# One-hots of five tiles by three stride-zero comparisons in a graph network's edge loop

### What is the reference?

```python
def reference(x, src, dst, edge_attr_64, ...):     # x 1024x128, 32768 edges, 64 features an edge
    h = relu(layernorm(x))
    # layer 0: a message for every edge, summed at both of its ends
    m = mlp3(concat([h[src], h[dst], edge_attr_64], axis=1))            # 320 -> 256 -> 256 -> 128
    summed = segment_sum(m, src, 1024) + segment_sum(m, dst, 1024)
    x = x + mlp3(concat([h, summed, attention(h)], axis=1))
    # layer 1: graph convolution over the same edges and loops
    h = relu(layernorm(x))
    deg = segment_sum(ones, col, n); dinv = rsqrt(deg)                  # col: dst and the loops
    out = segment_sum((dinv[row] * dinv[col])[:, None] * (h @ W)[row], col, n) + b
    return x + gelu(out)
```

### What was edited?

The ten comparisons of five tiles become three. First `columns` copies the five numbers `low` and the five numbers `key - base` of the half window into a small F16 buffer `five`. Then one `tensor_tensor` compares the iota, repeated over five tiles by a stride of zero, with the five numbers, each repeated over 128 columns by a stride of zero; two more do the same for `oh_key`, over two and three tiles. `oh_key` loses its padding (three parts of 86 columns in 88) and has 256 columns a tile. The additional window at the end keeps the old way (`one_hot`). In the group, the two copies stand where the first two pairs stood, `oh_low` of all five where the third stood, and the two `oh_key` comparisons where the fourth and the fifth stood.

```diff
-        oh_key = sb("oh_key", [P, HOT, VT, KR, KP], BF16)
+        oh_key = sb("oh_key", [P, HOT, VT, WK], BF16)
+        five = sb("five", [P, HOT, 2, 2, VT // 2], F16)
...
-                    mm = nc.tensor.matmul(bank[2][:, 0:KR * KN], oh_low[:, w % HOT, j, :], oh_key[:, w % HOT, j, :, 0:KN],
+                    mm = nc.tensor.matmul(bank[2][:, 0:WK], oh_low[:, w % HOT, j, :], oh_key[:, w % HOT, j, :],
...
                 if makes:
-                    tile0 = window_tile(i + 2)
-                    one_hots(i + 2, tile0, b, (0, 1))
+                    columns(i + 2, window_tile(i + 2), b)
                 if past:
                     incidence(g - 1, 1)
                 if nxt:
                     add_pairs(g + 1, 1 - b, i + b)
                 if makes:
-                    one_hots(i + 2, tile0, b, (2,))
+                    hot_low(i + 2, b)
...
                 if makes:
-                    one_hots(i + 2, tile0, b, (3,))
+                    hot_key(i + 2, b, 0, 2)
                 if nxt:
                     low_first(g + 1, 1 - b, 1)
                 if makes:
-                    one_hots(i + 2, tile0, b, (4,))
+                    hot_key(i + 2, b, 2, 3)
...
-            def one_hots(w, tile0, half, tiles):
-
-                if tiles[0] == 0:
+            def columns(w, tile0, half):
+
+                cols = bass.ds(tile0 + half * (VT // 2), VT // 2)
+                nc.vector.tensor_copy(five[:, w % HOT, half, 0, :], low_f[:, cols])
+                nc.vector.tensor_scalar(five[:, w % HOT, half, 1, :], key_f[:, cols], minus_base[:, bass.ds(w, 1)], None,
+                                        ALU.add).then_inc(five_ready, 1)
+
+            def hot_low(w, half):
+
+                dve.wait_ge(five_ready, 2 * w + half + 1)
+                if half == 0:
                     wait(dve, w_psum, w - 1)
-                base = minus_base[:, bass.ds(w, 1)]
-                for t in tiles:
-                    j = half * (VT // 2) + t
-                    hot = one_hot(w % HOT, j, tile0 + j, base)
-                    if t == VT // 2 - 1:
-                        hot.then_inc(w_hot, 1)
+                tiles = slice(half * (VT // 2), (half + 1) * (VT // 2))
+                nc.vector.tensor_tensor(oh_low[:, w % HOT, tiles, :],
+                                        iota_h[:, 0:P].unsqueeze(1).broadcast_to([P, VT // 2, P]),
+                                        five[:, w % HOT, half, 0, :].unsqueeze(2).broadcast_to([P, VT // 2, P]),
+                                        ALU.is_equal)
+
+            def hot_key(w, half, first, count):
+
+                tiles = slice(first, first + count)
+                j = half * (VT // 2) + first
+                hot = nc.vector.tensor_tensor(
+                    oh_key[:, w % HOT, j:j + count, :],
+                    iota_h[:, 0:WK].unsqueeze(1).broadcast_to([P, count, WK]),
+                    five[:, w % HOT, half, 1, tiles].unsqueeze(2).broadcast_to([P, count, WK]), ALU.is_equal)
+                if first + count == VT // 2:
+                    hot.then_inc(w_hot, 1)
```

More of the change, by code:

```diff
@@ L45, in gnn_preln_kernel @@
     WK = WD * NC
-    KR, KN, KP = 3, 86, 88
     MORE = NW * -(-TILES // VT)
@@ L188, in gnn_preln_kernel @@
         x1_sb = tab_all[:, KH * N + N:KH * N + 2 * N].rearrange("p (c d) -> p c d", c=NC)
-        tail_sb = oh_key[:, :, :, :, :].rearrange("p h t r n -> p (h t r n)").bitcast(F32)
+        tail_sb = oh_key[:, :, :, :].rearrange("p h t n -> p (h t n)").bitcast(F32)
         y_sb = tail_sb[:, 0:N].rearrange("p (c d) -> p c d", c=NC)
@@ L236, in gnn_preln_kernel @@
         w_hot = sem("w_hot")
+        five_ready = sem("five_ready")
         w_psum = sem("w_psum")
@@ L596, in more_windows @@
                     for j in range(VT):
-                        mm = nc.tensor.matmul(bank[2][:, 0:KR * KN], oh_low[:, 0, j, :], oh_key[:, 0, j, :, 0:KN],
+                        mm = nc.tensor.matmul(bank[2][:, 0:WK], oh_low[:, 0, j, :], oh_key[:, 0, j, :],
                                               start=(j == 0), stop=(j == VT - 1), skip_group_check=True)
@@ L963, in one_hot @@
                 nc.vector.tensor_scalar(oh_low[:, slot, j, :], iota_h[:, 0:P], low_f[:, bass.ds(tile, 1)], None, ALU.is_equal)
-                return nc.vector.tensor_scalar(oh_key[:, slot, j, :, 0:KN],
-                                               iota_h[:, 0:KR * KN].rearrange("p (r n) -> p r n", r=KR), key_f[:, bass.ds(tile, 1)], base,
+                return nc.vector.tensor_scalar(oh_key[:, slot, j, :], iota_h[:, 0:WK], key_f[:, bass.ds(tile, 1)], base,
                                                ALU.subtract, ALU.is_equal)
-            def one_hots(w, tile0, half, tiles):
-                if tiles[0] == 0:
-                    wait(dve, w_psum, w - 1)
-                base = minus_base[:, bass.ds(w, 1)]
-                for t in tiles:
-                    j = half * (VT // 2) + t
-                    hot = one_hot(w % HOT, j, tile0 + j, base)
-                    if t == VT // 2 - 1:
-                        hot.then_inc(w_hot, 1)
+            def columns(w, tile0, half):
[3 more added lines that the diff above has]
+                                        ALU.add).then_inc(five_ready, 1)
@@ L1094, in _ @@
             tile0 = window_tile(0)
[L1095 to L1098, removed]
+            for w, halves in ((0, (0, 1)), (1, (0,))):
+                tile0 = window_tile(w)
+                for half in halves:
+                    columns(w, tile0, half)
+                    hot_low(w, half)
+                    hot_key(w, half, 0, VT // 2)
             dve.wait_ge(pick_psum, 1)
```

### What does the profiler show before the change?

The page is one execution under the profiler, slowest core; times in us unless marked ns, Lnnn a source line. Parts: engine busy times, 40 slices in busy tenths (PEclk is TensorE's granted clock), DMA queues, the critical chain, the costliest instruction groups (busy, mean ns, idle before and its releaser), DMA issues.

```text
span 936.0 us, 13327 instructions
## 1 busy us (share of the span) xinstructions
PE 811.3 (87%) x4262; PEld 627.5 (67%) x4262; DVE 632.3 (68%) x1449; ACT 483.9 (52%) x649; POOL 607.2 (65%) x532
## 2 busy tenths in 40 slices
PE   5947989797989988989797998889799897998897
PEld 3525768575767866767675876668577675776667
DVE  5636768685867865867685775768677585865744
ACT  3205646465637745646464654556556564656441
POOL 3176767677667876877777787477777777775000
PEclk9966999999999997989899999799999999898999
DMA  4233333333333332333333233233333333332000
GB/s 135 96 118 100 110 95 102 110 97 110 90 112 96 104 118 86 116 95 104 109 97 107 90 112 117 72 100 108 107 113 103 112 97 101 93 116 74 1 1 23
DMA packets 42311, 90.02 MB, mean 96 GB/s; under 512 B 11009, under 2 KB 17666, under 8 KB 42242
## 3 DMA queue, kind: packets, MB, share of 16 engines
q0 software_dynamic: 24576, 67.14, 24.4%
q1 hardware_dynamic: 17666, 22.03, 7.6%
HBM read 86.51 MB, written 2.62 MB: 95 GB/s over the span
## 4 chain that ended last, share of the span: by engine, by line
PE 57%; another core or an unknown queue 20%; ACT 14%; issue 6%; DVE 1%; DMA 0%; DVEq 0%; SPq 0%; ACTq 0%
PE bank L575 16%; PE bank L554 13%; PE bank L564 12%; ACT dist L756 9%; PE bank L542 3%; PE bank L536 3%; ACT h_hi L744 2%; ACT h_sb L750 2%; PE bank L585 2%; PE bank L703 2%; ACT m_hi L763 1%; PE bank L662 1%; PE bank L496 1%; PE bank L516 0%
## 5 line engine op out<-in xcount | busy, mean ns | idle before, releaser
L418 POOL DMA_INDIRECT tab_sb<-table_a,ends_i x256 | 307.3, 1200 | 164.3 <-issue 68.6
L422 POOL DMA_INDIRECT tab_sb<-table_b,ends_i x256 | 289.8, 1132 | 78.2 <-issue 78.2
L915 DVE TENSOR_SCALAR inc<-dist,half_gap,times 128x1024 fp32r<-128x1024 f16 x256 | 210.4, 822 | 149.2 <-ACT dist L756 131.8
L756 ACT ACTIVATE dist<-iota_h,neg_mid 128x1024 f16<-128x1024 f16 x256 | 293.5, 1148 | 0.0
L750 ACT ACTIVATE h_sb<-bank,b_sb 128x512 f32<-128x512 f32 x128 | 87.4, 683 | 265.1 <-PE bank L554 134.5
L564 PE MATMUL bank<-w_sb,h_sb 128*128 128x128 f32 x1024 | 148.0, 306 | 56.6 <-ACT h_sb L750 54.1
L564 PEld LDWEIGHTS bank<-w_sb,h_sb 128*128 128x128 f32 x1024 | 139.2, 218 | 63.9 <-ACT h_sb L750 61.6
L575 PE MATMUL bank<-inc,m_hi 128*128 128x512 f32 x512 | 174.3, 422 | 0.3 <-DVE inc L915 0.3
L575 PE MATMUL bank<-inc,m_lo 128*128 128x512 f32 x512 | 161.6, 397 | 0.8 <-issue 0.8
L542 PEld LDWEIGHTS bank<-ident,tab_sb 128*128 128x128 f32 x512 | 60.4, 144 | 108.2 <-DVE tab_sb L955 50.2
L964 DVE TENSOR_SCALAR oh_key<-iota_h,key_f,minus_base 128x258 bf16<-128x258 f16 x330 | 132.2, 401 | 0.0
(11 more groups left out here) (170 smaller groups left out, 585.3 us busy)
## 6 DMA issues: line engine op xcount, KB each, us to landing
e_raw<-edge_attr_t SPq DMA_DIRECT2D x128, 128.0 KB
tab_sb<-table_a,ends_i POOLq DMA_INDIRECT x256
tab_sb<-table_b,ends_i POOLq DMA_INDIRECT x256
table_a<-tab_sb SPq DMA_DIRECT2D x1, 1024.0 KB, 4.6
table_b<-tab_sb SPq DMA_DIRECT2D x1, 1024.0 KB, 7.6
x_sb<-x SPq DMA_DIRECT2D x1, 512.0 KB, 4.3
w_sb<-mW SPq DMA_DIRECT2D x2, 256.0 KB, 3.4
out<-oh_key SPq DMA_DIRECT2D x4, 128.0 KB, 1.9
```

Source lines behind the costliest of these rows:

```text
L418: nc.gpsimd.indirect_dma_start(got[:, b, t, 0, :], None, table_a, bass.IndirectOffsetOnAxis(ap=ends_i[:, 0, tile:tile + 1], axis=0),).then ...
L422: nc.gpsimd.indirect_dma_start(got[:, b, t, 1, :], None, table_b, bass.IndirectOffsetOnAxis(ap=ends_i[:, 1, tile:tile + 1], axis=0),).then ...
L756: nc.scalar.activation(dist[:, t, :], iota_h[:, :], ACT.Abs, bias=neg_mid[:, bass.ds(g * GT + t, 1)]).then_inc(dist_ready, 1)
L915: nc.vector.tensor_scalar(inc[:, t, :], dist[:, t, :], half_gap[:, tile], times[:, tile], ALU.is_equal, ALU.mult).then_inc(inc_ready, 1)
```

### What were the times without the change?

| | before |
|---|---|
| time, median of 3 runs | 940.76 us (939.34 to 950.46) |
| the profiled execution, its span | 937.74 us, 936.0 us |
| TensorE (PE) busy, granted clock | 811.3 us (87%), 0.943 |
| VectorE (DVE) busy | 632.3 us (68%), 1449 instructions |
| ScalarE (ACT) busy | 483.9 us (52%) |
| GpSimd (POOL) busy | 607.2 us (65%), 597.1 us of it in 512 gathers |
| one-hots on VectorE | 132.2 us for 330 `oh_key`, 91.2 us for 330 `oh_low` |
| chain that ended last | PE 57%, unknown queue 20%, ACT 14%, issue 6%, DVE 1% |

### What was predicted before the run?

The prediction took TensorE and GpSimd's gather queue as nearly full, VectorE as having slack. About 20 us for longer gathers minus about 5 for earlier additions gave 15 us more: 955 us, between 932 and 985.

### Faster or slower?

Change in run time: +1.3%.

The changed kernel took 952.03 us (median of 10 runs, 944.01 to 962.34), the kernel before 939.45 us (median of 10, 932.86 to 950.46). The ratio is 1.0128, 95% interval 1.0083 to 1.0173: slower by 1.3%, beyond the noise, 12.6 us. The profiled execution of the change was one of its shorter ones (940.51 us, span 938.8 us, against 937.74 us and 936.0 us before), so the two traces show only 2.8 us of the difference in length, and their sums have to be read for kind more than for size.

The account below looks back on a forecast made before the run.

Parts of the forecast that it names:

- 20 us for held gathers: In the group loop, longer gathers exceed the queue's slack and add 0 to 40 us over 60 groups, 20 likely.
- 5 us for earlier pair additions: In the loop, incidence 1 and the pair addition come 0.8 us sooner, saving about 5 us, at most about 8.
- its own likely case: In each group, 1.2 us more gather time was called likely, against 1 us of slack in GpSimd's queue.
- VectorE's own time does not change: In each group, one-input comparisons costing 2.4 us become two-input ones and two copies, again costing 2.4 us.
- Two-input comparisons hold the gathers for 0.7 to 1.7 us more in a group: In the loop, gathers cannot read their indices until two-input comparisons end: 0.7 to 1.7 us more a group, 1.2 likely.
- More gather time on a nearly full queue makes the kernel slower: GpSimd's queue, with about 1 us slack in 12.8 us, then runs at 12.5 to 13.5 us a group.

### Why was the prediction right in its time and wrong in its reason?

**The time.** 955 us was forecast, slower by 1.5%; 952.03 us was measured, slower by 1.3% (ratio 1.0128, 1.0083 to 1.0173). The sum that led there had two terms, 20 us for held gathers less 5 us for earlier pair additions, and neither came out, so that the time was met is luck. The first term was also not what its own likely case gives: 1.2 us more a group on 11.8 us is 13.0 us against 12.8 us, 0.2 us in each of 60 groups, 12 us and not 20. (The 1.17 us for a gather is the mean of the whole span; in the 400 us of the other figures it is 1.19 us.)

**VectorE's own time does not change: right.** The ten one-input comparisons cost 2.4 us a group. The three two-input ones were put at 0.75, 0.62 and 0.9 us, and took 0.73, 0.60 and 0.86 us from start to start; busy time went from 632.3 to 630.8 us with 323 instructions fewer.

**Two-input comparisons hold the gathers for 0.7 to 1.7 us more in a group: missed.** In the two profiled executions gather time went from 597.1 to 606.5 us, 9.4 us over 64 groups, 0.15 us a group, about a fifth of the lowest value forecast and an eighth of the likely one. That such holds exist is right: a gather that began within incidence 1 took up to 2.77 us before and up to 3.48 us after, because it stood until the additions and `oh_low` behind them were done. The Trainium skill, in "SBUF — State Buffer", section "Who interferes with whom", states that a VectorE instruction with two SBUF inputs contends with a GpSimd instruction that reads SBUF; these holds agree with it. The same page, section "SBUF: two separate sides", has the loser fully blocked for the whole instruction. That agrees for incidence 1 itself: no gather that began over 0.14 us into it ended less than 0.8 us after its end. But a held gather did not always wait for the pair additions too: with the two-input `oh_low` comparison moved ahead of incidence 1, one that began 0.47 us into incidence 1 took 1.15 us, and its last 0.8 us ran beside the pair additions.

**More gather time on a nearly full queue makes the kernel slower: not what happened.** The change with `oh_low` made by five one-input comparisons in its place had no gather above 2.72 us and 35 us less of GpSimd time (581.2 against 616.6 us), and took 953.5 us, as the change; its gathers took 571.1 us, less than the 597.1 us of the kernel before, and it was 1.2% slower than that. Nor do two-input comparisons lengthen the gathers as such: in the order of the kernel before they brought gather time down to 529.9 us, and the kernel was faster, ratio 0.9887 (0.9829 to 0.9944).

**The earlier pair additions win about 5 us: wrong sign in the trace.** The additions came up sooner, but the gathers had not landed: VectorE's wait for them rose from 2.7 to 27.6 us in 400 us, and TensorE's wait for the additions from 12.4 to 20.3 us.

**The main cause of the measured outcome.** As far as the runs go, the 1.3% comes from two-input `oh_key` comparisons late in the group while nothing but two tiny copies stands ahead of incidence 1. Three kernels have two-input `oh_key` comparisons in the late places and none of two inputs ahead, and have 1.0128, 1.0124 and 1.0147 whatever kind and place `oh_low` has. With all comparisons of one input in the places of the change the ratio was 1.0041 (1.0003 to 1.0079) when they were three long ones, which also took VectorE 53 us less, and 0.995 on the median, in a spread from 909 to 958 us, when they were ten short ones. So the `oh_key` comparisons (or the copies that come with them) carry the loss, and not `oh_low` and not the order alone; the copies were not tried by themselves, and the spread leaves this less sure than what follows.

What is shown with a wide margin is that a two-input comparison right ahead of incidence 1 takes the loss away and more. With the five-tile `oh_low` comparison moved from behind the pair additions to ahead of incidence 1, all else as in the change, the kernel took 907.62 us, ratio 0.9669 (0.9603 to 0.9734), 4.5% below the change. With a spare one added there it took 909.52 us (0.9785). With the same columns compared there by five short one-input instructions it took 940.87 us (1.0147): to fill the place does not help, the long two-input instruction in it does. Over all eleven kernels the medians fall into two groups. The five with a two-input comparison last ahead of incidence 1 have ratios of 0.967 to 0.989 and 0 to 4 gathers above 1.9 us in 740 us; the six without have 0.995 to 1.015 and 15 to 32. The one that blurs the line is the kernel with ten short comparisons in the places of the change, two of whose six executions (909 and 917 us) are as short as those of the five. The change as it stands is on the wrong side of this, where the kernel before was already.

**How the time is lost.** In the records TensorE stands still and then runs at half its clock. Three stretches of one such event in the changed kernel (busy time and count of TensorE, its weight loads, VectorE, ScalarE and GpSimd, then the granted TensorE clock, the DMA share and GB/s):

```profile
511.00:520.70 9.70, 9.48 (x47) 6.74 (x45) 6.79 (x12) 2.41 (x3) 7.53 (x7) 1.00 0.41 122
520.70:525.10 4.40, 0.05 (x1) 0.00 (x0) 0.81 (x1) 2.39 (x3) 3.45 (x4) 1.00 0.34 101
525.10:529.00 3.90, 3.83 (x20) 3.58 (x21) 0.00 (x0) 0.31 (x2) 1.50 (x2) 0.58 0.29 88
```

By the records TensorE was busy for 9.48 of 9.70 us, idle for 4.4 us, and then had a granted clock of 0.58 on the mean of 3.9 us, most of them at 0.50, the lower of its two levels, 1.2 GHz; the sixteen matmuls of the messages took 3.29 us there and 1.95 us elsewhere. The Trainium skill, in "TensorE: Matmul & The Clock Gate", section "HAM oscillation — how this bites in real kernels", describes waits that leave the next work on a slow clock; this trace agrees, with 0.58 granted after the pause and 1.00 before it. Such pauses of over 3 us, between 90 and 830 us, go roughly with the spans of the profiled executions: 15 pauses of 74.8 us together at 958.0 us, 14 of 72.3 us at 949.0 us, 11 of 42.5 us at 936.0 us (before), 8 of 50.0 us at 938.8 us (after), 2 of 7.9 us at 898.2 us. The clock granted over the span does so too: 0.924, 0.922, 0.943, 0.935 and 0.966. The match is loose: 6 pauses of 30.7 us stand at 937.9 us, and 7 of 28.0 us at 918.4 us.

**What stays open.** The same trace says that TensorE, or what it reports, was behind well before that pause. Its matmuls for `h_sb` are recorded as done by 517.3, those of the scatter that the first row below waits for by 512.66, and the turns of the gathered rows by 520.75, but the engines that wait for them were released later:

```profile
515.88 0.83 DVE L916 TENSOR_SCALAR inc<-dist,half_gap,times 128x1024 fp32r<-128x1024 f16 x1 [0.94 <-PE bank L576]
520.15 0.60 PE L543 MATMUL bank<-ident,tab_sb 128*128 128x128 f32 x4
522.27 0.69 ACT L751 ACTIVATE h_sb<-bank,b_sb 128x512 f32<-128x512 f32 x1 [8.37 <-remote]
524.43 0.69 ACT L751 ACTIVATE h_sb<-bank,b_sb 128x512 f32<-128x512 f32 x1 [0.45 <-remote]
...
528.72 0.60 ACT L745 ACTIVATE h_hi<-bank 128x512 fp32r<-128x512 f32 x1 [3.59 <-remote]
```

From 505 to 510 us TensorE's releases came within 0.1 us of the recorded ends; from 515.78 to 524.41 us they came one every 2.2 us, at a granted clock of 1.00, and fell 3.1 to 7.1 us behind. Ends of matmuls are modelled in these records, so the recorded 4.4 us need not be idle time, and that TensorE stood still is not shown. What slows it or its releases, and why a two-input comparison ahead of incidence 1 makes such events rarer, was not tried. That it works by where the gathers fall is only argued: the counts of long gathers and of long pauses mostly fall together, but the kernel with one-input `oh_low` in the place of the change has fewer long gathers than the kernel before (20 against 26) and more pauses.

### What carries over to other kernels?

Where VectorE and GpSimd's gathers share a loop, look at the kind and length of each VectorE instruction and at what stands directly ahead of the long ones, not only at their sum: here one instruction in another place was worth 4.5% and one useless instruction 3.4%, at equal or greater busy time. A stride-zero comparison in place of many short ones saves instructions, not element time; look for where the saved instructions would have been waited for before counting on them. And test each term of a sum that came out right: this one was 3 us off in its total by luck, with both terms wrong.

### What did the runs show of the hardware that was not expected?

- A gather that is held by an incidence instruction (one tensor input, 128x1024, 0.80 us) goes on at its end if a two-input comparison ran directly ahead of the incidence (1.15 us in all), and stands until the two-input additions behind it are done if one-input comparisons ran there (2.41 us). Of the gathers that began 0.14 to 0.47 us into such an incidence, in the traces of eleven kernels, 71 of 74 were held on by the additions, and ended 1.4 us or more after the incidence, behind a one-input comparison or copy, 18 of 21 behind a reduction, none of 76 behind a two-input comparison, and none of 23 where VectorE had been idle just before. Of those that began 0.5 us in or later none of 109 was held on, whatever ran ahead. The two-input comparisons were also the longer instructions, so the kind and the length are not told apart.
- TensorE's releases can lag the recorded ends of its matmuls by several us: within 0.1 us at 505 to 510 us of the changed kernel's trace, 7.1 us for `h_sb`'s second half at 524.41 us.
- A one-input comparison with an iota repeated by stride zero over 640 elements took 538 ns, the two-input one 821 ns; over 512 elements 351 and 684 ns, over 768 elements 602 and 968 ns.
- A kernel with the order of the change and one-input comparisons varied from 909.19 to 957.56 us in six runs, 5%, where the others stayed within about 3%.
